# The order of the z and x fills, and the place of ScalarE's squares, in an eight-core hybrid layer kernel

## The chip, the cores and the metric

The kernel runs on the 8 cores of one Trainium2 chip. Each core handles 8 of the 64 images and the cores exchange nothing. Cores 0 to 3 form one die and cores 4 to 7 the other. The metric is the device time of the slowest core in microseconds (us). A core has five engines with a queue of instructions each: TensorE (PE in the profile; PEld is its weight load), VectorE (DVE), ScalarE (ACT), GpSimd (POOL) and SyncE (SP), which issues most DMAs. An engine runs its queue in order, and semaphores make one engine wait for another.

## What is computed

The input is `x` of 64 images x 64 channels x 32 x 32. The reference does four things in sequence:

- a group norm and a convolutional LSTM that runs over 63 diagonals of the image, added to `x`;
- a layer norm over the channels of each of the 1024 tokens of an image;
- two Mamba blocks, one forward and one backward. Each projects the token to `z`, `x`, `B`, `C` and `dt`, runs a convolution of four taps and a silu over `x`, `B`, `C`, takes `softplus(dt)`, and does a scan in chunks; the result is multiplied by `silu(z)`, normed by its root mean square and projected back to 64 channels. Both are added to the token;
- a second layer norm, a router that picks 2 of 8 experts for each token, the experts, and a last addition.

```python
yg = y.reshape(b, l, D_INNER) * jax.nn.silu(z)
yn = yg * jax.lax.rsqrt(jnp.mean(yg * yg, -1, keepdims=True) + EPS) * norm_w
...
t = t + _L1_attn_ref(_ln_t(t), ...)
t = t + _L1_ffn_ref(_ln_t(t), ...)
```

## The kernel before

After the LSTM a core works on its 8 images as 4 pairs. Each pair goes through two phases. In the **front** TensorE computes the projections ("fills"), each into one of four PSUM banks in rotation (`FB = 4`), and another engine reads the bank. In the **chunks** the scan runs over 8 chunks of 128 tokens. The output norm, the second layer norm, the router and the experts of a pair (the "late" steps) are threaded between the fills of the next pair's front. So there are four fronts: the first has no late steps in it, the next three have, and the late steps of the last pair run alone at the end.

The list `fills` holds 40 fills, by number: 0 to 3 `bc` (B and C), 4 to 11 `x`, 12 to 19 `z`, 20 to 27 `e` (decays), 28 to 31 `bt`, 32 to 39 `xt` (transposes). A fill of `x` is two products of 128 x 512 with all 128 rows of the array, which is four matmul instructions in float32 (line 559). A fill of `z` uses 64 rows, and the two of a pair (e = 0 and 1) use the two halves of the rows side by side, four instructions for both (line 562). Fills 0 to 19 are read by ScalarE with a Silu (line 913), fills 20 to 27 by ScalarE with an Exp (line 917). TensorE waits ahead of fill j until the reader of fill j - 4 is done; the second z of a pair waits for nothing, the first for both banks.

The order of the other work is set by the table `SCHED`: every engine runs a loop over the step j, does its share of fill j, then the pair's own steps placed at j, then the late steps of the pair before placed at j. Those that matter here:

- TensorE: `pe_project0` (step 4, line 581) projects the pair before back, `pe_turn_sum` (step 9, line 610) turns the sum to tokens, `pe_turn_experts` (step 20, line 504) turns the normed tokens back, `pe_route` (step 21, lines 627 and 628) computes the router's logits, `pe_turn_dt` stands at 26 (line 504), `turn_shares` (line 637) at 35, and the experts follow.
- VectorE: `dve_split0` and its like (step 12) prepare the decays, then come `dve_add` (line 1276), `dve_centre` (lines 1161 to 1167: mean and subtraction), `dve_var` (step 13, line 1171), `dve_scale` (step 16, line 1186), `dve_to_end` (18), `dve_dt_rows` (20, line 1241), and `select` (31, from line 1292), which picks the experts in some 21 small instructions.
- ScalarE: `act_u` (step 8, line 927), `act_norm_square` (step 9, line 871: squares of the centred tokens), `act_copy_normed` (18, line 960), `act_decay_end` (19, line 934, with a table load, line 933, as it needs Exp where the fills used Silu).
- GpSimd: the decay rows (line 1460) and then the root of the variance (lines 1466 and 1468), between line 1171 and line 1186.

A change to `SCHED` or `fills` moves instructions in these queues; what each waits for stays.

Of the kernel before, what the change touches and what calls it, by code (L numbers as in the profile page):

```python
# [42 lines left out]

SCHED = dict(
    pe_square1=1, pe_square0=2, pe_project1=2, pe_project0=4, pe_turn_sum=9, pe_turn_experts=20, pe_route=21, pe_turn_dt=26,
    act_softplus=-1, act_square=-1, act_rms1=-1, act_rms0=2, act_u=8, act_norm_square=9, pool_root=8, dve_decayed_c=41,
    act_copy_normed=18, act_decay_end=19, act_route=25, act_copy_dt=25,
    dve_dt_sum=0, dve_dt_scan0=3, dve_dt_scan1=4, dve_split0=12, dve_split1=12, dve_split_rows=12, dve_to_end=18,
    dve_dt_rows=20, dve_scale1=1, dve_scale0=4, dve_sum=5, dve_add=12, dve_centre=12, dve_var=13, dve_scale=16, dve_select=31,
    pe_shares=35, act_shares=33, act_out=41, ex8=40, ex0=35, ex1=35, ex2=35, ex3=35, ex4=35, ex5=35, ex6=35, ex7=35,  # L50
# [66 lines left out]
def build(nc, d, out):  # L117
    with ExitStack() as ctx:
# [198 lines left out]
        fills = [("bc", b, u, 0) for b, u in both]  # L317
        xf = [("x", b, u, e) for b, u in both for e in range(2)]
        zf = [("z", b, u, e) for b, u in both for e in range(2)]

        fills += xf + zf
        fills += [("e", b, u, e) for e in range(2) for u in range(NU) for b in range(2)]
        fills += [("bt", b, u, 0) for b, u in both]
        fills += [("xt", b, u, e) for e in range(2) for b, u in both]
# [1322 lines left out]
```

## Time and profile before

| | |
|---|---|
| median of 3 runs | 662.98 us (660.26 to 665.42) |
| the profiled execution | 659.17 us |
| span of its slowest core (5) | 657.3 us |
| spans of the cores | 653.4 to 657.3 us |
| PE, DVE, ACT, POOL busy on core 5 | 80%, 65%, 50%, 39% of the span |
| chain that ended last | PE 57%, DVE 20%, ACT 13%, issue 5% |

The fronts of core 5 lie at about 150 to 187 us, 243 to 304 us, 363 to 425 us and 482 to 545 us. "Idle before" in a row is time in which the engine had nothing to run; the name behind it is what ended it. PEclk is the clock granted to TensorE as a share of full speed.

### The profile page before, as it was taken

To read this page: it belongs to the slowest core of one execution; us is meant where nothing else is said; L and a number is where in the kernel's file an instruction comes from. 1 tells how busy PE (TensorE), PEld (TensorE's weight loads), DVE (VectorE), ACT (ScalarE), POOL (GpSimd) and SP (SyncE) were. 2 spreads that over 40 slices of the span, in tenths; PEclk is the share of its full clock that TensorE was granted. 3 is DMA by queue.
4 is the path that set the end of the run, shared out by engine and by line. 5 is a ranking of instruction groups with operands and counts; after the bars stand their busy time and mean duration, and the time that the engine had idled before them with its cause. 6 is when DMAs were issued, how large, how long until landed. Compare 5 with 4: busy or idle time off the path is not lost.

```text
span 657.3 us, 18951 instructions; the slowest of 8 cores (653.4 to 657.3 us)
## 1 busy us (share of the span) xinstructions
PE 525.1 (80%) x8040; PEld 325.6 (50%) x8040; DVE 429.2 (65%) x862; ACT 329.8 (50%) x730; POOL 255.0 (39%) x351
## 2 busy tenths in 40 slices
PE   0069999819969889989887998988899888997356
PEld 0057776713348653354666345457743363773232
DVE  0758788437365956677797586777747687683354
ACT  0065555445654579470456948135687552464100
POOL 0124565200656740612686042247620621791100
PEclk9999999658896889889798997988799789698559
DMA  9200001112200000520110052010004121000021
GB/s 230 93 2 5 4 4 52 53 32 59 69 0 19 20 2 9 120 65 0 34 35 3 1 128 66 1 33 3 2 2 93 36 65 30 4 5 1 15 50 32
DMA packets 10093, 24.34 MB, mean 37 GB/s; under 512 B 2428, under 2 KB 5656, under 8 KB 8984
## 3 DMA queue, kind: packets, MB, share of 16 engines
q1 hardware_dynamic: 8472, 21.58, 13.3%
q10 hardware_dynamic: 1536, 1.55, 1.0%
q8 instruction: 63, 1.03, 0.6%
q14 instruction: 22, 0.18, 0.1%
HBM read 6.87 MB, written 3.67 MB: 16 GB/s over the span
## 4 chain that ended last, share of the span: by engine, by line
PE 57%; DVE 20%; ACT 13%; issue 5%; ACTq 2%; POOL 2%; DMA 1%; POOLq 0%; DVEq 0%
PE ps L455 9%; PE ps L559 8%; PE ps L759 4%; PE ps L744 4%; PE ps L662 4%; PE ps L581 4%; DVE sb_work L1381 4%; PE ps L504 3%; PE ps L646 3%; PE ps L554 3%; PE ps L768 3%; DVE sb_work L1167 2%; PE ps L570 2%; PE ps L562 2%; DVE sb_work L1255 2%
## 5 line engine op out<-in xcount | busy, mean ns | idle before, releaser
L1039 ACT ACTIVATE sb_work<-ps 128x512 f32<-128x512 f32 x128 | 71.5, 600 | 64.3 <-PE ps L731 64.1
L455 PE MATMUL ps<-sb_work 64*64 64x128 f32 (+31 forms) x2536 | 82.5, 268 | 3.5 <-DVE sb_work L1143 1.3
L1381 DVE TENSOR_TENSOR sb_work<-sb_work,ps 128x512 f32<-128x512 f32 x96 | 61.2, 681 | 32.9 <-ACT sb_work L1044 22.4
L1460 POOL TENSOR_TENSOR sb_work<-sb_work,sb_hdelta 128x512 bf16<-128x512 f32 x32 | 37.3, 1201 | 111.6 <-DVE sb_work L1222 111.6
L455 PEld LDWEIGHTS ps<-sb_work 64*64 64x64 f32 x2536 | 67.3, 143 | 13.9 <-DVE sb_work L1143 10.5
L1495 POOL TENSOR_TENSOR sb_work<-sb_work 128x256 f32<-128x256 f32 x64 | 48.6, 779 | 44.5 <-DVE sb_work L1255 44.5
L559 PE MATMUL ps<-sb_work,sb_wc 128*128 128x512 f32 x128 | 64.2, 657 | 0.0
L744 PE MATMUL ps<-sb_work 32*128 32x128 f32 x256 | 52.5, 332 | 7.1 <-DVE sb_work L1381 6.7
L1503 POOL TENSOR_TENSOR sb_work<-sb_work 128x512 f32<-128x512 f32 x32 | 40.9, 1277 | 38.3 <-ACT sb_work L1039 38.3
L1325 DVE TENSOR_TENSOR sb_work<-sb_work,ps 128x512 f32<-128x512 f32 x64 | 41.1, 683 | 19.5 <-PE ps L646 19.5
L1520 POOL TENSOR_TENSOR sb_work<-sb_work 128x256 f32<-128x256 f32 x64 | 46.6, 748 | 13.6 <-DVE sb_work L1399 13.5
L759 PE MATMUL ps<-sb_work 128*32 128x128 f32 x1024 | 43.9, 325 | 9.6 <-DVE sb_work L1399 7.9
L744 PEld LDWEIGHTS ps<-sb_work 32*128 32x128 f32 x256 | 39.4, 216 | 19.2 <-DVE sb_work L1381 8.4
L1442 POOL TENSOR_TENSOR sb_work<-sb_work 128x128 f32<-128x128 f32 (+30 forms) x62 | 24.6, 396 | 62.3 <-ACT sb_work L866 36.9
L504 PE MATMUL ps<-sb_ident,sb_work 128*128 128x128 f32 x128 | 26.2, 356 | 23.0 <-DVE sb_work L1186 19.2
L559 PEld LDWEIGHTS ps<-sb_work,sb_wc 128*128 128x128 f32 x128 | 25.6, 206 | 35.2 <-issue 34.5
L913 ACT ACTIVATE sb_work<-ps,sb_cols 128x512 f32<-128x512 f32 x48 | 31.5, 685 | 22.1 <-PE ps L559 20.8
L1149 DVE TENSOR_TENSOR ps<-ps,sb_work 64x128 f32<-64x128 f32 (+30 forms) x124 | 33.4, 269 | 13.8 <-ACT sb_work L866 9.4
L759 PEld LDWEIGHTS ps<-sb_work 128*32 128x32 f32 x1024 | 32.6, 129 | 16.8 <-DVE sb_work L1399 9.1
L1474 POOL TENSOR_TENSOR sb_work<-sb_work 128x1024 f32<-128x1024 f32 x8 | 18.7, 2358 | 53.6 <-DVE sb_work L1251 53.6
L974 ACT ACTIVATE sb_work<-ps 128x512 f32<-128x512 f32 x8 | 4.8, 598 | 68.5 <-PE ps L662 68.5
L1399 DVE SCALAR_TENSOR_TENSOR sb_work<-sb_work,sb_cols,ps 128x256 f32<-128x256 f32 x64 | 28.5, 476 | 13.7 <-PE ps L768 13.7
(178 smaller groups left out, 1085.3 us busy)
## 6 DMA issues: line engine op xcount, KB each, us to landing
sb_work<-sb_work SPq DMA_DIRECT2D x48, 256.0 KB, 4.6
out<-sb_work SPq DMA_DIRECT2D x8, 256.0 KB, 3.2
sb_work<-t_scratch SPq DMA_DIRECT2D x3, 512.0 KB, 3.6
sb_work<-in_x SPq DMA_DIRECT2D x4, 256.0 KB, 7.6
sb_work<-in_x ACTq DMA_DIRECT2D x4, 256.0 KB, 6.6
t_scratch<-sb_work SPq DMA_DIRECT2D x1, 768.0 KB, 5.2
sb_reset<-in_reset SPq DMA_DIRECT2D x1, 512.0 KB, 6.9
sb_work<-in_share_of SPq DMA_DIRECT2D x1, 512.0 KB, 7.2
```

The costliest lines, as they stand in the source:

```text
L455: ins = mm(to(h), w[rows, m], rhs[rows], start=start, stop=stop, skip_group_check=True, tile_position=(C * h, C * (h ^ GATE_AT[g][2])))
L504: t = nc.tensor.transpose(dst[:, Q * (k % KH):Q * (k % KH + 1)], src[:, Q * k:Q * k + Q], ident[:])
L559: ins = mm(o, wc[:, e, jj, 0:DI], xs[:, a:a + HALF], start=jj == 0, stop=jj == 1)
L744: ins = mm(ps[:, 4, Q * q:Q * q + Q], BCS[p0:p0 + 32, b, Q * c:Q * c + Q], C4[p0:p0 + 32, q, Q * c:Q * c + Q], start=True, stop=True, tile ...
L759: ins = mm(ps[hs, bank, ys], XDT[:, q, c, hs], LMS[k % 2][:, q, h, :], start=q % 2 == 0, stop=k == 0, skip_group_check=True, tile_position ...
L1039: do(LMS[k % 2][:, q, :, :], ps[:, q, :].rearrange("p (h t) -> p h t", h=HEADS), ACT.Exp, bias=0.0).then_inc(exp_done.sem, 1)
L1325: tt(XW[i % NST], XD[:, b, HALF * u:HALF * u + HALF], ps[:, 4 + i % 2, :], ALU.mult).then_inc(scaled.sem, 1)
L1381: tt(LM[:, q, :, :], LM[:, q, :, :], ps[:, 4, Q * q:Q * q + Q].unsqueeze(1).to_broadcast([P, HEADS, Q]), ALU.mult).then_inc(m_done.sem, 1)
L1460: tt(V[:, k, :, :], W2[:, Q * k:Q * k + Q].unsqueeze(1).to_broadcast([P, HEADS, Q]), hdelta[:].unsqueeze(2).to_broadcast([P, HEADS, Q]), A ...
L1495: tt(hv(XDEC[:, k % 2, 2 * e:2 * e + 2, :]), hv(XDT[:, 2 * e:2 * e + 2, c, :]), ZT[:, c, 2 * e:2 * e + 2, HEADS:2 * HEADS].unsqueeze(3).to ...
L1503: tt(LM, LM, GS[k % 2].unsqueeze(1).to_broadcast([P, HEADS, Q]), ALU.mult).then_inc(mp_done.sem, 1)
L1520: tt(SZ[:, qs, cs], SZ[:, qs, cs], XC[:, qs, cs], ALU.mult).then_inc(yg_done.sem, 1)
```

## The change

The list of fills now puts z fills in pairs between x fills. By number: 4, 5, 6 are x, 7 and 8 z, 9 x, 10 and 11 z, 12 x, 13 and 14 z, 15 x, 16 and 17 z, 18 and 19 x. The number of fills and their arithmetic stay. Four ScalarE steps move: `act_u` from 8 to 10, `act_norm_square` from 9 to 18, `act_copy_normed` from 18 to 20, `act_decay_end` from 19 to 21. As the last is now at or behind the first `e` fill (20), the table load that stood in `decay_end` is issued in `fill` at fill 20 ahead of its Exp.

```diff
-    act_softplus=-1, act_square=-1, act_rms1=-1, act_rms0=2, act_u=8, act_norm_square=9, pool_root=8, dve_decayed_c=41,
-    act_copy_normed=18, act_decay_end=19, act_route=25, act_copy_dt=25,
+    act_softplus=-1, act_square=-1, act_rms1=-1, act_rms0=2, act_u=10, act_norm_square=18, pool_root=8, dve_decayed_c=41,
+    act_copy_normed=20, act_decay_end=21, act_route=25, act_copy_dt=25,
...
-        fills += xf + zf
+        fills += xf[0:2]
+        for m in range(4):
+            fills += [xf[2 + m], *zf[2 * m:2 * m + 2]]
+        fills += xf[6:8]
```

## Rows read from the trace of the kernel before

In the timelines the columns are start us, us, engine, line, operation, out<-in, shape and count; in brackets the idle time before and what ended it.

**Rows 1.** Cores: span and mean granted clock of TensorE.
```profile
core 1: 657.3 us, clock 0.874
...
core 5: 657.3 us, clock 0.883
```

**Rows 2.** Chain of waits, core 5, third front: start us, us, what.
```profile
393.67 2.02 DVE sb_work L1167
...
398.52 2.95 POOL sb_work L1468
```

**Rows 3.** Timeline of ScalarE, core 5, third front: start us, us, instruction, idle before.
```profile
395.78 1.06 ACT L871 ACTIVATE sb_work<-sb_work 128x1024 f32<-128x1024 f32 x1 [5.51 <-DVE sb_work L1167]
...
405.12 1.28 ACT L933 ACT_TABLE_LOAD   x1
```

**Rows 4.** Timeline of TensorE, core 5, third front.
```profile
380.69 8.85 PE L559 MATMUL ps<-sb_work,sb_wc 128*128 128x512 f32 x20
...
390.25 3.60 PE L559 MATMUL ps<-sb_work,sb_wc 128*128 128x512 f32 x8
...
398.05 2.10 PE L562 MATMUL ps<-sb_work,sb_wz 64*128 64x512 f32 x8 [3.14 <-ACT sb_work L913]
...
415.30 0.63 PE L637 MATMUL ps<-sb_ident_bf,sb_shares 128*32 128x128 bf16 x32 [0.54 <-DVE sb_shares L1312]
```

**Rows 5.** Timeline of VectorE, core 5, third front.
```profile
390.08 1.28 DVE L1276 TENSOR_TENSOR sb_work<-sb_work,ps 128x512 f32<-128x512 f32 x2 [1.58 <-PE ps L610]
...
401.49 1.23 DVE L1186 SCALAR_TENSOR_TENSOR sb_work<-sb_work 128x1024 f32<-128x1024 f32 x1 [3.40 <-POOL sb_work L1468]
...
408.71 0.28 DVE L1292 TENSOR_REDUCE sb_work<-ps 128x16 f32<-128x128 f32 x1
```

**Rows 6.** Timeline of TensorE, core 5, where the row tiling changes.
```profile
172.34 0.59 PE L559 MATMUL ps<-sb_work,sb_wc 128*128 128x512 f32 x1
...
172.86 1.99 PE L562 MATMUL ps<-sb_work,sb_wz 64*128 64x512 f32 x8
...
400.34 1.13 PE L562 MATMUL ps<-sb_work,sb_wz 64*128 64x512 f32 x4 [0.20 <-ACT sb_work L913]
```

**Rows 7.** Timelines of TensorE and ScalarE, core 1, third front.
```profile
378.56 9.21 PE L559 MATMUL ps<-sb_work,sb_wc 128*128 128x512 f32 x20
...
388.65 4.38 PE L559 MATMUL ps<-sb_work,sb_wc 128*128 128x512 f32 x8
...
393.65 1.06 ACT L871 ACTIVATE sb_work<-sb_work 128x1024 f32<-128x1024 f32 x1 [5.15 <-DVE sb_work L1167]
...
413.42 0.63 PE L637 MATMUL ps<-sb_ident_bf,sb_shares 128*32 128x128 bf16 x32
```

**Rows 8.** Stretches: busy us by engine (first core 1, then core 5), PEclk, DMA.
```profile
385.00:395.00 10.00, 9.30 (x26) 3.94 (x24) 6.64 (x8) 3.85 (x5) 8.55 (x8) 0.83 0.58 130
...
516.00:522.00 6.00, 5.11 (x12) 1.81 (x12) 2.60 (x3) 3.98 (x8) 3.62 (x3) 0.50 0.00 0
...
608.00:638.00 30.00, 11.44 (x82) 9.02 (x81) 13.60 (x31) 3.65 (x6) 3.19 (x2) 0.50 0.15 36
```

**Rows 9.** Timelines of VectorE and TensorE, core 5, last pair's late steps.
```profile
618.32 1.23 DVE L1186 SCALAR_TENSOR_TENSOR sb_work<-sb_work 128x1024 f32<-128x1024 f32 x1 [3.40 <-POOL sb_work L1468]
...
625.48 0.59 PE L628 MATMUL ps<-sb_router,sb_work 128*128 128x16 f32 x2
```

**Rows 10.** Timeline of TensorE, core 5, fourth front, after the squares.
```profile
526.40 0.59 PE L628 MATMUL ps<-sb_router,sb_work 128*128 128x16 f32 x2
...
535.82 0.63 PE L637 MATMUL ps<-sb_ident_bf,sb_shares 128*32 128x128 bf16 x32
```

**Rows 11.** Timelines of TensorE and ScalarE, core 1, first front.
```profile
157.68 16.75 PE L559 MATMUL ps<-sb_work,sb_wc 128*128 128x512 f32 x32
...
181.19 1.06 ACT L934 ACTIVATE sb_work<-sb_work 128x1024 f32<-128x1024 f32 x1
...
183.99 1.04 PE L504 MATMUL ps<-sb_ident,sb_work 128*128 128x128 f32 x8
```

## The prediction

> **What bounds the kernel now.** I read the spans first: cores 1 and 5, one of each die, both end at 657.3 us [rows 1], so a forecast must hold for both. Then the chain of waits in a front with late steps. It doesn't run through the Silus or the z fills but through the second layer norm: VectorE adds the result (line 1276), takes the mean, centres; ScalarE squares; VectorE sums; GpSimd takes the root for 2.95 us; VectorE scales; TensorE turns the tokens and computes the router's logits; VectorE selects; then the experts [rows 2]. The timelines show what that does to the others. ScalarE reaches the squares behind fill 9 and sits idle 5.51 us, as the tokens aren't centred yet [rows 3]. Behind it TensorE runs out of free banks and idles 3.14 us in the z fills [rows 4]. Both waits are off the chain. On the chain VectorE waits only 1.58 us for TensorE's turn (line 610) [rows 5].
>
> So the fills are side work, and a new order pays only where it brings the squares, or what is behind them, forward. I count everything from the start of the run of x fills, 380.69 on core 5 [rows 4]; the squares began 15.09 us behind it [rows 3]. The three fronts with late steps repeat this: 15.09 on all three fronts of core 5, and 15.10, 15.09 and 16.09 on core 1.
>
> **Part 1: TensorE's way to fill 18.** The squares now stand behind fill 18, so they can't start before TensorE has done six x fills (5, 6, 9, 12, 15, 18), four pairs of z and the turn of line 610. An x fill is four strides of 0.43 us (3.60 us less the 0.59 of the last, over 7), so 1.72. The turn takes 0.87 (390.25 less the end of five fills at 380.69 + 0.10 + 8.59) [rows 4]. A z pair in an unbroken run costs 0.86 (1.99 less 1.13) [rows 6]. But a change between 128 rows and 64 rows costs: 0.52 instead of 0.43 from the last x start to the first z start, and 0.11 more in the first stride (1.13 less 0.59 is 0.54) [rows 6]. That is 0.20 for a change, 0.09 of it ahead of it; I take the same for the way back, which the trace shows only against another tiling (the 0.10 above). Its bounds are 0 and 0.20. Before there was one such change in a front up to the z, now there are eight. The sum: 6 x 1.72 + 4 x 0.86 + 8 x 0.20 + 0.87 + 0.10 = 16.33 us. The Silu of fill 18 (0.69) and the handover add 0.8, so the squares start at 17.13 instead of 15.09: **+2.04 a front on core 5**.
>
> The Trainium skill, TensorEngine Tiling (Array Packing), section Key Properties, says that changing the tiling mode, not just the tile, drains TensorE. [...] Without that drain the sum would be 14.73, and the squares would come at 15.5.
>
> Core 1 is worse off. Its granted clock is 0.83 over 385 to 395, where core 5 has 1.00 [rows 8], and the eight instructions of two x fills take 4.38 instead of 3.60, over 1.2 times as long [rows 4, 7]; in strides 0.53 against 0.43, a factor of 1.23. Up to now much of this hid behind VectorE's chain. The second batch of x began 10.09 behind the first there [rows 7] (10.29, 10.09 and 10.59 in the three fronts) against 9.56 on core 5; from there 6.77 us of the new way are left, times 1.23 is 8.33. With 0.8 the squares start at 19.42, 19.22 and 19.72: **+4.3, +4.1 and +3.6 on core 1**. VectorE is done centring before that, so its wait of 1.58 may vanish at no gain.
>
> **Part 2: from the squares to the experts.** Up to the end of line 1186 nothing changes: 5.71 + 1.23 = 6.94 [rows 3, 5]. The table load (1.28, rows 3) moves ahead of this and hides in ScalarE's wait: a gain of up to 1.28 in VectorE's way to the selection (line 1292, 6.0 behind line 1186). But TensorE, which used to do z fills at this time, has now nothing to do after fill 20: about 18.6 to 24.1 behind the start, over 5 us. What does its clock do? After 3.14 us of idling it fell to 0.50 in the fourth front [rows 8]. In the last pair's late steps, where the turn and the router come after a long idle time, it was 0.50 from 608 to 638 [rows 8], and the way from line 1186's end (619.55) to the last logit (626.07) took 6.52 [rows 9]. The same work now stands behind a like gap, so I take 6.52 and not the 4.0 of a full clock (402.72 to 406.75): the last logit comes 13.46 behind the squares.
>
> From there to line 637 two ways end last. VectorE's selection takes 6.59 (408.71 to 415.30) [rows 4, 5], which gives 20.1. TensorE still has six e fills, the turn of dt and 32 transposes; in the fourth front at 0.50 for most of it this took 8.83 (526.99 to 535.82) [rows 10], which gives 22.3. I take the middle, 21.2, as low stretches end after 3 to 7 us of dense work there. Before it was 19.52 on core 5 in the third front, 19.61 and 21.20 in the others; on core 1 19.77 [rows 7], 19.53 and 19.83. So **+3.3 for core 5 and +4.5 for core 1** over three fronts (0 and +3.3 more at the ends for core 1: +1.2 to +7.8).
>
> **Part 3: the first front**, which has no late steps. On core 1 the x fills begin at 157.68 and take 16.65 to the next [rows 11]. Four pairs with eight changes add 5.0, so fill 19 is done at 179.4, its Silu at 180.3; the load 1.28 and two Exps bring line 934 to 182.6 instead of 181.19 [rows 11]. The turn of dt behind it moves from 183.99 to 185.0: **+1.0** (core 5: +0.8). With free changes it would be 0.
>
> `act_u` at 10 costs nothing: its rows were ready, and fill 20, the first to need them, comes later. No DMA moves in its queue; the spread of the normed tokens starts some 4 us later, and its reader, the experts, moves too.
>
> **Sum.** Core 1: 12.1 + 4.5 + 1.0 = +17.6; core 5: 6.1 + 3.3 + 0.8 = +10.2. The slowest core is then core 1 at 675, and against the profiled execution's 659.17 this makes 676.8. The median of the runs, 662.98, lies 3.8 higher and would give 680.6. I predict **678**, between the two.
>
> **Rivals.**
> - *The clock stays up.* If TensorE keeps 1.00 through turn and router, the hidden load counts: selection 4.7 behind line 1186, line 637 at 6.94 + 4.7 + 6.59 = 18.2 to 18.9 behind the squares. Core 1 then loses 12.1 + 1.0 - 2.4 = 10.7: 670 to 674. For it: in the third front of core 5 the clock survived 3.14 us. Against it: the gap is now over 5 us. 0.10.
> - *Die 0 isn't throttled.* Then both cores lose about 10: 669 to 673. The Trainium skill, TensorE: Matmul & The Clock Gate, Part 1, says the whole die goes to 13/16 when a third core runs dense matmuls. Die 0 does so here [rows 8], die 1 does not. As the new stretch is denser, I expect 0.8 again. 0.08. Both rivals together give +3 to +4, within 1%.
> - *Slack takes it up.* Changes between tilings cost nothing on the way back and the chunks behind absorb part: +3 to +6, no measurable change, 666 to 669. The chain shows no idle step that would. 0.14.
> - *Faster.* TensorE is not the bound: z pairs ride along nearly free and fill 18 is done before VectorE has centred. It decides at 14.3 us behind the start of the x fills; I count 16.33. Then the 1.58 of VectorE and the load's 1.2 come off: -2.7 a front, three times, and -0.5 in the first: 651 to 654. 0.07.
>
> **How the numbers follow.** Forecast 0.61. A difference under 1% (6.6 us) can't be told from none. Slower: forecast and the two first rivals, 0.61 + 0.10 + 0.08 = 0.79, less 0.01 for both together; same: 0.15; faster 0.07. The range: from 665, which takes in the rivals and part of the third, to 685, the upper end of part 2 (+21) on the median.
>
> **What would show it.** The squares 17 us behind the x run on core 5 and 19 to 20 on core 1, with ScalarE no longer idle before them but right behind fill 18; a gap of 5 us in TensorE ahead of line 504; a PEclk near 0.5 over turn and router; the first logits' maximum 13.5 us behind the squares. If the squares come at 15.5 or earlier on core 5, the price of the changes is wrong; if line 637 comes 18 to 19 behind them, the clock.

## The result and the profile after

The changed kernel takes 672.27 us (median of 4 runs, 671.62 to 674.23), the kernel before 663.25 (660.26 to 665.42) beside it. The ratio is 1.0144, with an interval of 1.0099 to 1.0189: slower, by 9.0 us. I had forecast 678 and a range of 665 to 685. The direction and the range held, and the size was too large by 5.7 us. The profiled execution took 672.34 us. Of some kernels single executions are slower, when one die shows a lower clock than the other: medians here count them, ratios leave them out.

All lines from the fills on stand four later in the changed kernel: 871 is now 875, 1186 is 1190, 1292 is 1296, 504 is 508, 637 is 641, 559 and 562 (the x and z fills) are 563 and 566.

First the spans of the cores of the changed kernel (us, mean granted clock). Core 1, which I took for the slowest, is not; all cores lie within 4 us.

```profile
core 1: 667.1 us, clock 0.877
...
core 4: 670.5 us, clock 0.875
core 5: 669.3 us, clock 0.874
```

The timeline of TensorE, core 5, third front (start us, us, instruction, idle before), which answers to [rows 4]:

```profile
389.40 3.70 PE L563 MATMUL ps<-sb_work,sb_wc 128*128 128x512 f32 x8
393.03 1.13 PE L566 MATMUL ps<-sb_work,sb_wz 64*128 64x512 f32 x4
394.09 1.98 PE L563 MATMUL ps<-sb_work,sb_wc 128*128 128x512 f32 x4
395.91 1.03 PE L614 MATMUL ps<-sb_ident,sb_work 128*128 128x128 f32 x8
396.88 1.13 PE L566 MATMUL ps<-sb_work,sb_wz 64*128 64x512 f32 x4
397.94 1.99 PE L563 MATMUL ps<-sb_work,sb_wc 128*128 128x512 f32 x4
399.85 1.13 PE L566 MATMUL ps<-sb_work,sb_wz 64*128 64x512 f32 x4
400.91 1.99 PE L563 MATMUL ps<-sb_work,sb_wc 128*128 128x512 f32 x4
...
407.42 0.38 PE L570 MATMUL ps<-sb_work,sb_sele 128*128 128x512 bf16 x1
413.47 1.97 PE L508 MATMUL ps<-sb_ident,sb_work 128*128 128x128 f32 x8 [5.67 <-DVE sb_work L1190]
...
416.18 0.59 PE L632 MATMUL ps<-sb_router,sb_work 128*128 128x16 f32 x2
...
427.21 0.63 PE L641 MATMUL ps<-sb_ident_bf,sb_shares 128*32 128x128 bf16 x32
```

The fills now run without a stop; the 3.14 us of idle time in the z fills is gone. In its place TensorE idles 5.67 us ahead of the turn of line 508. The z fills, which used to stand in TensorE's queue while ScalarE, VectorE and GpSimd did the layer norm, are now done before the squares start. ScalarE and VectorE in the same front, which answer to [rows 3, 5]:

```profile
405.91 0.69 ACT L917 ACTIVATE sb_work<-ps,sb_cols 128x512 f32<-128x512 f32 x1 [0.83 <-PE ps L563]
406.49 1.05 ACT L875 ACTIVATE sb_work<-sb_work 128x1024 f32<-128x1024 f32 x1
...
400.39 2.02 DVE L1171 TENSOR_TENSOR sb_work<-sb_work 128x1024 f32<-128x1024 f32 x1
407.57 1.22 DVE L1175 TENSOR_REDUCE sb_work<-sb_work 128x16 f32<-128x1024 f32 x1 [5.17 <-ACT sb_work L875]
412.19 1.22 DVE L1190 SCALAR_TENSOR_TENSOR sb_work<-sb_work 128x1024 f32<-128x1024 f32 x1 [3.40 <-POOL sb_work L1472]
```

The centred tokens were ready at 402.41 and weren't squared before 406.49. ScalarE's 5.51 us of idle time, off the chain, has become 5.17 us of waiting on VectorE, 1.09 of which is the squaring itself and 4.08 are the wait for fill 18.

How the end moves, from the start of the run of x fills to line 637 (now 641): on core 5 it was 34.70, 34.61 and 36.29 us in the three fronts and is 38.63, 37.81 and 38.26, so +9.1 us. On core 1 it was 34.63, 34.86 and 35.92 and is 38.26, 38.66 and 37.85, so +9.4 us. The first front, from its first x fill to its chunks, grew from 34.21 to 37.03 on core 5: +2.8. The two make +11.9, and the span of core 5 grew by 12.0 (657.3 to 669.3). On core 1 they make +11.7 with the first front's +2.3, and its span grew by 9.8; the rest lies in the chunk stretches, which vary (last section).

### The profile page after: what moved, and what is told of

It reads as the page before. It is cut to its first block, busy times and chain, and to the rows that moved or that the text cites. A ratio compares the mean times of both kernels' runs of the same rounds, so it can differ in the third digit from the quotient of the medians.

```text
span 670.5 us, 18939 instructions; the slowest of 8 cores (666.5 to 670.5 us)
## 1 busy us (share of the span) xinstructions
PE 524.8 (78%) x8028; PEld 328.6 (49%) x8040; DVE 430.2 (64%) x862; ACT 331.2 (49%) x730; POOL 255.3 (38%) x351
## 3 DMA queue, kind: packets, MB, share of 16 engines
q1 hardware_dynamic: 8472, 21.58, 13.1%
## 4 chain that ended last, share of the span: by engine, by line
PE 60%; DVE 18%; ACT 10%; issue 5%; POOL 2%; ACTq 2%; DMA 1%; POOLq 0%; DVEq 0%
PE ps L459 8%; PE ps L563 8%; PE ps L748 5%; PE ps L763 4%; PE ps L508 4%; PE ps L585 4%; PE ps L666 4%; DVE sb_work L1385 3%; PE ps L558 3%; PE ps L566 3%; PE ps L574 2%; PE ps L650 2%; PE ps L772 2%; PE ps L632 2%; DVE sb_work L1259 2%
## 5 line engine op out<-in xcount | busy, mean ns | idle before, releaser
L563 PE MATMUL ps<-sb_work,sb_wc 128*128 128x512 f32 x128 | 62.4, 622 | 0.0
L508 PE MATMUL ps<-sb_ident,sb_work 128*128 128x128 f32 x128 | 29.6, 390 | 40.4 <-DVE sb_work L1190 36.4
L1524 POOL TENSOR_TENSOR sb_work<-sb_work 128x256 f32<-128x256 f32 x64 | 46.6, 748 | 13.1 <-DVE sb_work L1403 13.0
L508 PEld LDWEIGHTS ps<-sb_ident,sb_work 128*128 128x128 f32 x128 | 22.0, 201 | 47.5 <-DVE sb_work L1190 38.5
L563 PEld LDWEIGHTS ps<-sb_work,sb_wc 128*128 128x128 f32 x128 | 22.8, 192 | 38.5 <-issue 26.7
```

The costliest lines, as they stand in the source:

```text
L508: t = nc.tensor.transpose(dst[:, Q * (k % KH):Q * (k % KH + 1)], src[:, Q * k:Q * k + Q], ident[:])
L563: ins = mm(o, wc[:, e, jj, 0:DI], xs[:, a:a + HALF], start=jj == 0, stop=jj == 1)
L1524: tt(SZ[:, qs, cs], SZ[:, qs, cs], XC[:, qs, cs], ALU.mult).then_inc(yg_done.sem, 1)
```

## Experiments

Eight kernels ran in two sets of four (e1 to e4; r1, r2, e5 and e6), each set on one chip. The kernel before took 659.71 us beside the first set (13 runs, 658.12 to 661.61) and 659.31 beside the second. Ratios are to it, within the set. My theory: the place of the squares behind fill 18 costs most (their start is late), the clock after the long gap the rest, and the order of the fills only sets how late fill 18 is. The rival: the changes of tiling cost the time, wherever the squares stand. In what follows "behind the start" means behind the start of the run of x fills.

**e1_order_only.** The new order with the steps at their old places.

```diff
-... act_u=10, act_norm_square=18, ...
-... act_copy_normed=20, act_decay_end=21, ...
+... act_u=8, act_norm_square=9, ...
+... act_copy_normed=18, act_decay_end=19, ...
```

> The new order of fills with the old places of the four ScalarE steps (8, 9, 18, 19). My theory (T): the new order alone is not what costs, the place of the squares is. The trace of after shows the tokens centred 13.0 us behind the start of the x run, so with the squares at 9 they start at 13.1 to 13.5 instead of 17.1 (after) or 15.1 (before). But ScalarE stops at fill 9 until then, as before, and the rest of the fills (two x and two z pairs behind the banks that are free) comes late, so that TensorE reaches the turn of the normed tokens at about 22 us, later than its data (20.0). The first logits' maximum then stands at 27 to 29 us behind the x run (28.0 before, 30.6 after). Time: 660 to 668, and the 0.81 clock of die 0 in the later fronts stays away if the order is what took it away. Rival (R1): the eight changes of tiling are what costs; then this kernel is nearly as slow as after, 669 to 673.

Measured: 668.91 us, ratio 1.0151 (1.0129 to 1.0173). The order alone, with early squares, costs as much as the whole change did in the first comparison (1.0144), and less than beside r2 below (1.0201). So my claim that the order alone is not what costs is wrong: the time lies just above my 660 to 668, next to the rival's 669 to 673, and the first logits' maximum stands 30.0 to 31.4 behind the start, where I expected 27 to 29. The timelines of ScalarE, VectorE and TensorE, core 5, third front:

```profile
396.39 1.06 ACT L875 ACTIVATE sb_work<-sb_work 128x1024 f32<-128x1024 f32 x1 [4.28 <-DVE sb_work L1171]
...
397.98 1.69 PE L566 MATMUL ps<-sb_work,sb_wz 64*128 64x512 f32 x4 [4.17 <-ACT sb_work L917]
399.60 3.08 PE L563 MATMUL ps<-sb_work,sb_wc 128*128 128x512 f32 x4
...
407.42 1.04 PE L508 MATMUL ps<-sb_ident,sb_work 128*128 128x128 f32 x8
...
409.02 0.69 ACT L917 ACTIVATE sb_work<-ps,sb_cols 128x512 f32<-128x512 f32 x1
409.73 1.28 ACT L937 ACT_TABLE_LOAD   x1
411.03 1.06 ACT L938 ACTIVATE sb_work<-sb_work 128x1024 f32<-128x1024 f32 x1
...
403.46 1.23 DVE L1190 SCALAR_TENSOR_TENSOR sb_work<-sb_work 128x1024 f32<-128x1024 f32 x1 [4.76 <-POOL sb_work L1472]
412.12 1.28 DVE L1245 SCALAR_TENSOR_TENSOR sb_work<-sb_work,sb_cols 128x1024 f32<-128x1024 f32 x1 [4.27 <-ACT sb_work L938]
```

The squares came at 13.1 behind the start and the end at 36.6 to 38.0. ScalarE waits 4.28 us in front of the squares with copies of fills queued behind it, TensorE runs out of banks in turn (4.17 us idle ahead of a z pair), and its clock falls to 0.50 for 3.4 us (an x fill takes 3.08 instead of 1.98). The late fills hold TensorE's turn of line 508, 24.12 behind the start where it was 22.09 before, and then ScalarE: the last Silu and the table load (1.28) stand ahead of line 938, which VectorE needs before it selects, so that VectorE waits 4.27 us. So a long wait on ScalarE is harmless only while what is queued behind it is harmless.

**e2_places_only.** The old order with the new places (the reverse of the diff of e1, made in the kernel before).

> The old order of fills (all x, then all z) with the new places of the four steps (10, 18, 20, 21). T: the squares come behind fill 18, now the seventh z. Seven x fills (12.1 us), the turn (0.9), then ScalarE's Silus of seven z at 0.5 each (5.0 with the first handover) put them at about 18.0 us behind the start of the x run, and the first logits' maximum 13.48 behind them as in after: three fronts 0.9 later than in after, so 673 to 678, on die 0 more if its clock falls to 0.81 again (up to 682). R1 (the changes of tiling cost): there are few here, so it should be faster than after, about 665. For the clock of die 0: if 0.81 is back in the later fronts, the order of the fills is what removed it; if not, the later squares are.

Measured: 670.28 us, ratio 1.0171 (1.0146 to 1.0197). The squares start 18.02 behind the start, as expected, 2.93 later than before; the first logits' maximum comes 13.48 behind them, as in the changed kernel. With the two z and x blocks of the old order there is one change of tiling ahead of fill 18, and the time is no better, far from the 665 that the rival would give: the changes of tiling are not needed for the loss. The time is also below my 673 to 678. The timeline of VectorE, core 5, third front:

```profile
393.69 2.01 DVE L1167 TENSOR_TENSOR sb_work<-sb_work 128x1024 f32<-128x1024 f32 x1
399.81 1.22 DVE L1171 TENSOR_REDUCE sb_work<-sb_work 128x16 f32<-128x1024 f32 x1 [4.11 <-ACT sb_work L871]
```

Each half costs 1.5 to 1.7%, and both together cost 1.4 to 2.0%. They don't add. I read both as one mismatch between the place of the squares and the time at which the tokens are centred, but it works by two ways: too early in one half (ScalarE and the banks stall) and too late in the other.

**e3_squares14.** The changed kernel with the squares behind fill 14.

```diff
-... act_norm_square=18 ...
+... act_norm_square=14 ...
```

> After with one number changed: the squares behind fill 14 instead of 18. T: in after the Silu of fill 14 ends 12.7 us behind the start of the x run and the tokens are centred at 13.0, so neither waits for the other. The squares start at 13.1 instead of 17.1; TensorE's gap ahead of the turn shrinks from 5.7 to about 2 us, its clock is likely to stay up, and line 1292 of before starts some 11.7 to 13.5 behind the squares, line 637 18.3 to 21 behind them. Per front 4.0 plus 0 to 2.7 less than after, three times: 12 to 20 us less, 652 to 660. R1: the order's changes of tiling cost the 9 us, so it stays at 668 or above. Rival 2: the fills left over (15 to 19) come into TensorE's and ScalarE's way and return some of it: 660 to 665.

Measured: 659.55 us (10 runs), ratio 0.9993 (0.9977 to 1.0009). One number takes all of the loss back, with all eight changes of tiling still in the front: the rival falls. ScalarE, VectorE and TensorE, core 5, third front:

```profile
394.87 1.06 ACT L875 ACTIVATE sb_work<-sb_work 128x1024 f32<-128x1024 f32 x1 [0.40 <-DVE sb_work L1171]
...
401.95 1.22 DVE L1190 SCALAR_TENSOR_TENSOR sb_work<-sb_work 128x1024 f32<-128x1024 f32 x1 [4.77 <-POOL sb_work L1472]
...
403.23 1.97 PE L508 MATMUL ps<-sb_ident,sb_work 128*128 128x128 f32 x8 [3.05 <-DVE sb_work L1190]
```

ScalarE reaches the squares 0.40 us before the tokens are centred, so they start as early as their input allows. They start at 13.10 behind the start and not at 15.09, which is 2.0 us a front earlier than before, and still the kernel is not faster. The second row says where it goes: VectorE waits 4.77 us for GpSimd's root instead of the 3.40 of [rows 5]. The root stands behind eight decay rows there, which are not yet done when the sums are; 1.37 of the 2.0 us is lost in that queue, and TensorE's gap ahead of the turn (3.05 us, then a clock of 0.50 over 403 to 413) takes more than the rest. The end comes 34.2 to 35.6 behind the start, against 34.6 to 36.3 before. The time is at the upper edge of my 652 to 660, and two of my steps missed: I expected a gap of about 2 us and a clock that stays up.

**e4_keep_busy.** The changed kernel, with 24 products that nobody reads in the gap ahead of the turn.

```diff
+                if ahead is not None:
+                    await_(pe, read_by[17][0], ahead, read_by[17][1])
+                    for _ in range(24):
+                        mm(ps[:, 1, :], sele[:, 0, :], U[:, 0:HALF], start=True, stop=True)
                 await_(pe, ln_step[1], t, 5)
```

> After with 24 products of 128 x 512 in bf16 put on TensorE ahead of the turn of the normed tokens in the three fronts with late steps; their result lands in a bank that the next fill overwrites, so nothing else changes. They fill the idle time (5.7 us at 0.5 or 1.0 of the clock; 24 take 5.1 us at the full clock). It prices the low clock by itself. T (low clock costs part of it): the granted clock stays at 1.00 over turn and router; the first logits' maximum stands 11.6 to 12.0 behind the squares instead of 13.48, line 637 18.3 to 19.5 instead of 21.2: 5 to 9 us less, 663 to 667. Rival: the clock falls for another reason or costs nothing on the path, 670 to 673.

Measured: 666.79 us, ratio 1.0113 (1.0093 to 1.0133), and within what was expected. The changed kernel's 672.27 and 671.55, some 5 us more, belong to other comparisons (ratios 1.0144 and 1.0201), so this difference is a rough one; inside a front the rows show it without that doubt. TensorE, core 5, third front (lines behind the new ones are four later again: 636 is the router, 1194 the scaling):

```profile
402.06 5.34 PE L624 MATMUL ps<-sb_work,sb_sele 128*128 128x512 bf16 x24
407.89 1.09 PE L508 MATMUL ps<-sb_ident,sb_work 128*128 128x128 f32 x8 [0.49 <-DVE sb_work L1194]
...
409.77 0.38 PE L636 MATMUL ps<-sb_router,sb_work 128*128 128x16 f32 x2
```

The turn takes 1.09 us where it took 1.97, a router product 0.38 where it took 0.59. The first logits' maximum comes 11.6 us behind the squares (13.5), line 637's matmul 18.5 (21.2, here 20.7 to 21.9). The low clock therefore costs some 1.9 us on the way to the first maximum in each front, and 2.7 us to line 637's matmul (mean of all cores), although the squares are as late as in the changed kernel. Extra work of no use made the kernel faster, as nothing waited for it and TensorE did what came behind it at its full clock. The stretches of core 5 (length, busy us and instructions of PE, PEld, DVE, ACT, POOL; PEclk, DMA share, GB/s), the changed kernel over turn and router first, and e4 over the products and the turn second:

```profile
413.00:423.00 10.00, 9.26 (x45) 7.24 (x46) 7.53 (x15) 4.76 (x9) 0.00 (x0) 0.51 0.46 107
```

```profile
402.00:410.00 8.00, 6.99 (x39) 3.45 (x37) 4.57 (x4) 3.98 (x6) 3.19 (x2) 1.00 0.00 0
```

**r1_before_again and r2_after_again.** Both kernels unchanged, in one set. They ask what became of the clock of 0.81 on die 0.

> The kernel before, unchanged, profiled again beside the others of this call. If the granted clock of 0.81 that die 0 had between the first and the third column run of its late fronts belongs to the old order of fills, it is here again: squares at 19.2 to 19.7 us behind the start of the run of x would be its price after the change, and core 1 of this run would show 16.1 against 15.1 on core 5. If it belonged to that one execution or chip (e2_places_only, with the same old order, had none of it), all eight cores stand at 15.1. Time 658 to 665 us either way.

> The changed kernel, unchanged. If pairing the fills is what took away the clock of 0.81, r1_before_again has it and this one does not; if the chip or the moment decides, both have it or neither. The forecast's term for core 1 (squares at 19.2 to 19.7 us) would come true only where this run shows 0.81. Expected: squares at 17.1 us on all cores, ratio 1.011 to 1.019, 668 to 674 us.

Measured: 658.61 us (1.0006, 0.9985 to 1.0027) and 671.55 us (1.0201, 1.0178 to 1.0225). The change costs about 13 us here, just above the 1.011 to 1.019 that I expected and more than in the first comparison, whose interval is wider and touches this one. In r1 core 1 has no 0.81 in the column fills of its third front, and its squares stand 15.09 behind the start as on every other core, first the stretch of the profile before and then that of r1:

```profile
386.00:397.00 11.00, 9.38 (x28) 4.01 (x28) 6.63 (x7) 5.42 (x8) 9.87 (x10) 0.80 0.41 97
```

```profile
386.00:397.00 11.00, 8.32 (x27) 3.58 (x25) 8.09 (x8) 4.46 (x7) 9.00 (x8) 1.00 0.58 129
```

Neither of the two has 0.81 anywhere, so the lower clock belonged to that one execution or chip, not to the old order. Whether the order changes its chance where it does occur stays open: the profile after, on which it was missing from the late fronts, had it in the first front on both dies, as the profile before had.

**e5_root6.** The changed kernel with the squares at 14 and GpSimd's root ahead of decay row 6.

```diff
-... act_norm_square=18, pool_root=8 ...
+... act_norm_square=14, pool_root=6 ...
```

> The changed kernel with the squares behind fill 14 and GpSimd's root ahead of decay row 6 instead of behind row 7. Theory (the squares, then the root, then the turn, then the first logits are one chain, and TensorE idle ahead of the turn costs its clock): squares at 13.1 us behind the start of the run of x; VectorE's wait for the root falls from 4.77 us in e3_squares14 to about 3.4; TensorE's idle ahead of the turn from 3.05 to about 1.6, which may leave the clock up; line 637's matmul at about 31.5 us behind the start instead of 34.2 to 35.6. Three fronts of 3 to 4 us less than e3_squares14 (659.6): 646 to 655 us. Rival (the root is not late, it waits for the sums of squares, or the clock falls all the same): 656 to 660 us.

Measured: 658.16 us, ratio 1.0002 (0.9980 to 1.0023): the rival's value, no gain in time. Of my steps the wait for the root and the clock of the turn came true; the gap (2.51, not 1.6) and the end (33.8 to 35.1 behind the start, not 31.5) did not. ScalarE, VectorE, GpSimd and TensorE, core 5, third front:

```profile
391.75 1.06 ACT L875 ACTIVATE sb_work<-sb_work 128x1024 f32<-128x1024 f32 x1 [0.40 <-DVE sb_work L1171]
...
397.45 2.05 DVE L1190 SCALAR_TENSOR_TENSOR sb_work<-sb_work 128x1024 f32<-128x1024 f32 x1 [3.40 <-POOL sb_work L1472]
399.43 3.30 DVE L1231 TENSOR_TENSOR sb_work<-sb_work 64x1024 f32<-64x1024 f32 x2
...
397.39 3.02 POOL L1464 TENSOR_TENSOR sb_work<-sb_work,sb_hdelta 128x512 bf16<-128x512 f32 x2
...
399.56 1.09 PE L508 MATMUL ps<-sb_ident,sb_work 128*128 128x128 f32 x8 [2.51 <-DVE sb_work L1190]
```

The wait for the root is back to 3.40, and the turn runs at full clock (1.09). But the two decay rows that now stand behind the root run at the same time as VectorE's scaling: line 1190 takes 2.05 us (1.22 in e3) and line 1231 takes 3.30 (2.47), 0.83 us more each. Of the two decay rows one takes 1.04 us and the other 2.02. Of the 1.37 us gained 0.83 is lost before the turn, which starts 20.91 behind the start instead of 21.46; the other 0.83 is lost ahead of the selection. After 402 TensorE is busy without a gap and still at a clock near 0.50 until 409, so the end comes only 0.7 us a front earlier than in e3 (mean of all cores). Here are its two stretches, 0.98 through the turn and 0.53 after it:

```profile
396.00:402.00 6.00, 2.97 (x18) 1.64 (x18) 4.52 (x3) 4.14 (x6) 4.40 (x3) 0.98 0.00 1
402.00:409.00 7.00, 7.00 (x36) 5.55 (x36) 6.16 (x15) 3.62 (x8) 0.00 (x0) 0.53 0.65 153
```

So the fall was put off by some microseconds, not avoided. That VectorE and GpSimd slow each other is read from the overlap of these rows; I didn't run a kernel that takes the rows away altogether.

**e6_fours.** The changed kernel with z in groups of four, squares still at 18.

```diff
-        fills += xf[0:2]
-        for m in range(4):
-            fills += [xf[2 + m], *zf[2 * m:2 * m + 2]]
-        fills += xf[6:8]
+        fills += xf[0:3]
+        fills += zf[0:4]
+        fills += xf[3:6]
+        fills += zf[4:8]
+        fills += xf[6:8]
```

> The changed kernel with the fills of z in groups of four (x 4 to 6, z 7 to 10, x 11 to 13, z 14 to 17, x 18 and 19) instead of pairs, squares still behind fill 18. Theory (a change between the two tilings costs about 0.20 us on TensorE, and the squares stand behind all of them): squares at 16.3 us behind the start of the run of x instead of 17.1, some 2 to 3 us less in all than the changed kernel, 668 to 671 us. Rival (the changes cost nothing by themselves, the distance comes from the number of fills alone): squares at 17.1, no difference.

Measured: 672.54 us, ratio 1.0223 (1.0199 to 1.0247), no better than the changed kernel beside it (1.0201). The squares stand at 17.50 behind the start, later and not earlier: both expectations missed. TensorE, core 5, third front (all lines are one later in this kernel: 564 x, 567 z):

```profile
382.44 1.99 PE L567 MATMUL ps<-sb_work,sb_wz 64*128 64x512 f32 x6
384.35 1.09 PE L615 MATMUL ps<-sb_ident,sb_work 128*128 128x128 f32 x8
385.37 1.12 PE L567 MATMUL ps<-sb_work,sb_wz 64*128 64x512 f32 x2
386.43 5.42 PE L564 MATMUL ps<-sb_work,sb_wc 128*128 128x512 f32 x12
391.77 1.99 PE L567 MATMUL ps<-sb_work,sb_wz 64*128 64x512 f32 x8
393.69 3.70 PE L564 MATMUL ps<-sb_work,sb_wc 128*128 128x512 f32 x8
```

The price of a change is there. The undisturbed group of four takes 1.92 us (391.77 to 393.69), two pairs take 2.12; the run of twelve x instructions takes 5.34, three runs of four take 5.65 in the changed kernel. That saves 0.20 and 0.31. But the first group with the turn of line 615 inside it takes 3.99 us, where the same work took 3.09 in the changed kernel. The turn stands at step 9, and fills 9 and 10 are the two z of one pair here, so it splits them. Fill 10 alone takes 1.12 us (385.37), as long as a whole pair (1.13 in the changed kernel): the two no longer run side by side, which costs the 0.86 of a pair. Sum: +0.90 - 0.31 - 0.20 = +0.39, and 0.41 was measured. My expectation counted the changes in the list of fills and forgot the step that stands between two of them.

**All runs by one measure.** The time of the slowest core also holds the scatter of the chunk stretches (last section). The table leaves it out: it has the mean of the eight cores of each profiled execution, and adds up the three fronts with late steps, from the start of the run of x fills to line 637's matmul.

| kernel | squares behind the start, us | three fronts, us |
|---|---|---|
| before; again (r1) | 15.1 to 16.1; 15.1 | 105.8; 104.8 |
| changed; again (r2) | 17.1; 17.1 | 115.0; 115.1 |
| e1, order only | 13.1 | 112.3 |
| e2, places only | 18.0 | 116.7 |
| e3, squares at 14 | 13.1 | 105.3 |
| e4, products in the gap | 17.1 | 106.9 |
| e5, and root at 6 | 13.1 | 103.1 |
| e6, z in fours | 17.5 | 116.1 |

The change costs 9 to 10 us here. e4 takes 8 of them back without moving the squares, and e3 takes all back with the clock still low behind its gap. So the low clock weighs more than my theory gave it, and the two shares overlap and can't be added: late squares open the gap, and the clock is low behind it. In e4's profile the rest of the 7 us that it is slower than before lies outside these fronts, in stretches that vary. e5 is the shortest of all by 1.7 us against r1, which its time doesn't show.

Not run: e3 with useless products ahead of the turn, which by e4 would keep the clock up behind early squares. That it beats the kernel before is a guess from e3 and e4 and stays open. Of the kernels that ran, none is measurably faster than before.

## Why the prediction was right or wrong, point by point

- **What bounds the kernel: right.** The chain through the second layer norm set the end. e3 moves the squares alone, e2 moves the four steps without the fills, and the time follows: +11 us with the squares at 18.02 behind the start, none at 13.1. It is not one for one, as e3 shows: squares 2.0 us earlier bring nothing while GpSimd's queue is next.
- **Part 1, core 5: right.** The squares stand 17.09 behind the start, predicted 17.13; the sum +6.0 us over three fronts, predicted +6.1. The 0.20 us for a change of tiling holds in both directions: between its neighbours an x fill takes 1.91 us (397.94 to 399.85) where I had 1.72 without changes, and a z pair 1.06 (399.85 to 400.91) where I had 0.86. e6 agrees: its two undisturbed groups have the 0.11 of a first stride three times less and the 0.09 ahead of a change twice less, 0.51 us, and saved 0.51. The drain that the Trainium skill names (TensorEngine Tiling (Array Packing), Key Properties) is there: the sum without it, 15.5, is ruled out by the row.
- **Part 1, core 1: wrong, and this is the step that failed.** I carried the 0.83 clock of [rows 8] over and put the squares at 19.42, 19.22 and 19.72. They stand at 17.10, 17.09 and 17.10. The term was +12.1 and is +5.0 (against 15.10, 15.09 and 16.09 before). These 7.1 us are more than the whole miss of 5.7. The rival "die 0 isn't throttled", to which I gave 0.08 and 669 to 673 us, is what happened. The reason against it, that a denser stretch would be throttled too, took one execution's clock for a property of the kernel; r1 shows the same kernel without it. The Trainium skill, TensorE: Matmul & The Clock Gate, Part 1, speaks of a limiter that takes the whole die to 13/16 when a third core is dense. In this case 0.81 stands in all late fronts of the four cores of die 0 in one execution, on die 1 for 5 us in its first front, and nowhere in another execution of the same kernel with the same work (r1), so the measurement, not that rule, decides how often to expect it.
- **Part 2: right.** The first logits' maximum came 13.48 behind the squares, predicted 13.46, on all cores; the gap ahead of the turn was 5.67 us (over 5), the clock 0.51 through turn and router. Line 641's matmul came 20.7 to 21.9 behind the squares, predicted 21.2. The term for core 5 was +3.1 (predicted +3.3), for core 1 +4.35 (+4.5). e4 shows by trial that it is the clock: with it up, the turn takes 1.09 again. The rival "the clock stays up" had its right place and about its right size there (18.2 to 19.9 behind the squares in e4, 18.2 to 18.9 worked out).
- **Part 3: right in kind, the term mis-sized by the same clock.** In the comparison of the profiles the turn of dt in the first front moved from 24.63 to 26.07 behind the first x fill on core 5 (+1.4, predicted +0.8), and the chunks by +2.8. Between r1 and r2, where no core is throttled, it moves from 23.57 to 24.47, +0.90, and the chunks from 33.71 to 34.39 on core 5. The rest of the +2.8 goes with the clock: core 5 had 0.81 for 9.0 us of the first front in the profile after and for 4.8 in that before, and then 0.50 for 6.8 us over the turn and the transposes against 3.4.
- **The sum: wrong for core 1, near for core 5.** Core 5 was forecast at +10.2, and its span grew by 12.0. Had I forecast by core 5 alone, the profiled execution's 659.17 would have given 669.4 and the median 673.2. That this meets the measured 672.27 so well is partly luck: part 3 was too small for that execution, and the +9.0 us between the medians is less than the about +13 between r1 and r2.
- **The rivals of the other side.** "Slack takes it up" and "faster" didn't come: ScalarE was done with fill 18 4 us after the tokens were centred, and not before. That the order and the places each cost as much alone as together, as e1 and e2 show, stood in none of my cases.

## What to carry to other kernels

A side step on a queue has a due time: place it behind the fill that ends just when its input is ready, and count what the next engine does while it waits, as its clock behind the gap can cost as much as the delay (e4). Earlier stalls the queue and what waits for its banks (e1), later stalls the chain (e2, the change); one number moved the time by 2% here. Before pulling a step forward, read who is next on the chain and what stands in that engine's queue (GpSimd's decay rows), or the gain ends there. And don't multiply a clock seen in one execution into a forecast: look whether the other die, or a second profile, shows it.

## What the runs showed of the hardware that I had not expected

Twenty-four products that nobody reads shortened the kernel by about 5 us, as the clock behind them stayed at 1.00. A VectorE operation of 1.22 us took 2.05 with a GpSimd row beside it, and of the two GpSimd rows there one took 1.04 us and the other 2.02 (e5).

The stretch of the chunks has two lengths, about 64.5 and 67.5 us, in both kernels and not by core: in r2 core 5 has 64.79, 64.43 and 67.38 us from one front's chunks to the next front's run of x fills, core 6 has 67.78, 67.41 and 66.88, and the spans are 663.4 and 670.9. Just behind the first front these two cores differ in the clock (core 5, then core 6):

```profile
194.00:212.00 18.00, 15.76 (x376) 12.86 (x376) 12.91 (x26) 10.02 (x22) 13.52 (x18) 0.81 0.10 32
```

```profile
194.00:212.00 18.00, 15.18 (x256) 12.19 (x260) 10.57 (x18) 7.62 (x16) 11.52 (x12) 0.53 0.01 2
```

Core 6 runs at the low clock for 17 us there, core 5 for 7. The six lengths go with it: the four of 66.9 to 67.8 us have 17 to 20 us at 0.50 in them, the two of 64.4 and 64.8 have 10 and 14. In the ten profiles every stretch between two of the three late fronts that has about 10 us at 0.50 takes 83.4 to 84.2 us from line 637's matmul to the next run of x fills (63 stretches), and every one with 20 us or more takes 86.5 to 88.6 (40 stretches). This scatter of 3 us a front is as large as what the change costs a front, so that one core's span says less than the distances inside its fronts. What makes the clock fall for longer in one stretch than in another of the same work stays open.
